# Edges of 0 and -1, a conversion that takes two rows in turns, and biases added by a one-row product

## The edit

`edge` holds 0 and -1 where it held 0 and 1. The conversion walks the two rows of its tile in turns (the row is the inner index). The masks become a logical "and" and an addition, and with the sign in `edge` the wide tiles use the weights themselves, so the negated copies and GpSimd's work on them are gone. The biases are added inside the output projection as one more matmul with a single row, where GpSimd added them to x; the subtraction that took them out of beta again is gone.

```diff
-            def add_biases(g, i):
-                if g == 0:
-                    pool.wait_ge(s_bias, 1)
-                pool.wait_ge(s_xk[g % 2], DMA * (g // 2 + 1))
-                add_to_x(g, bias_all, i).then_inc(s_xb, 1)
...
-                if u in (30, 31) and g < NG - 1:
-                    add_biases(g, u - 30)
...
-            for i in range(2):
-                add_biases(NG - 1, i)
...
-            def make_y(r):
...
-                pool.wait_ge(s_wh, r + 1)
-                nc.gpsimd.tensor_scalar(y_hi[:, at, :], w_hi[:, place_h, tiles, DV:DX], -1.0, 0.0,
-                                        ALU.mult, ALU.add).then_inc(s_yp, 1)
-                pool.wait_ge(s_wlo, r + 1)
-                nc.gpsimd.tensor_scalar(y_lo[:, at, :], w_lo[:, place_h, tiles, DV:DX], -1.0, 0.0,
-                                        ALU.mult, ALU.add).then_inc(s_yp, 1)
...
+                if kind == "Wo":
+                    pe.wait_ge(s_bias, 1)
...
-                                            start=(f == 0), stop=(f == FT - 1))
+                                            start=(f == 0), stop=(f == FT - 1 and kind != "Wo"))
+                    if kind == "Wo" and f == FT - 1:
+                        last = nc.tensor.matmul(o[:, t * F:t * F + F], ones[0:1, :], bias_all[0:1, :],
+                                                start=False, stop=True)
...
                 if jt % PT == 0:
-                    pe.wait_ge(s_yp, 2 * r + 2)
+                    pe.wait_ge(s_wh, r + 1)
+                    pe.wait_ge(s_wlo, r + 1)
...
-                    for w, y in ((w_hi, y_hi), (w_lo, y_lo)):
-                        if both:
-                            last = nc.tensor.matmul(o[:, DV:DX], edge[:, jt, (t0 + t) * P:(t0 + t + 1) * P],
-                                                    y[:, y_at(q, jt), :], start=False, stop=False,
-                                                    skip_group_check=True)
-                        else:
-                            last = nc.tensor.matmul(o[:, DV:DX], n_bufs[:, made % 4, tok], w[:, h, jt, DV:DX],
-                                                    start=False, stop=False, skip_group_check=True)
+                    rest = edge[:, jt, (t0 + t) * P:(t0 + t + 1) * P] if both else n_bufs[:, made % 4, tok]
+                    for w in (w_hi, w_lo):
+                        last = nc.tensor.matmul(o[:, DV:DX], rest, w[:, h, jt, DV:DX],
+                                                start=False, stop=False, skip_group_check=True)
...
+            def in_turns(a):
+
+                return a.rearrange("p j n -> p n j")
...
-                nc.vector.tensor_scalar(edge[:, 2 * c:2 * c + 2, g * GROUP:(g + 1) * GROUP], adj_in[:, s % 2, :, :],
-                                        0.0, None, ALU.not_equal).then_inc(s_edge, 1)
+                nc.vector.tensor_scalar(in_turns(edge[:, 2 * c:2 * c + 2, g * GROUP:(g + 1) * GROUP]),
+                                        in_turns(adj_in[:, s % 2, :, :]), 0.0, 1.0, ALU.is_equal, ALU.subtract).then_inc(s_edge, 1)
...
-                dve.wait_ge(s_bias, 1)
-                nc.vector.tensor_tensor(beta_all[:, :], beta_all[:, :], bias_all[:, :],
-                                        ALU.subtract).then_inc(s_diff, 1)
...
-                                        2 * CLIP, -CLIP, ALU.mult, ALU.add).then_inc(s_ch, 1)
+                                        -2 * CLIP, -CLIP, ALU.mult, ALU.add).then_inc(s_ch, 1)
...
-                dve.wait_ge(s_xb, 2 * g + i + 1)
+                dve.wait_ge(s_xk[g % 2], DMA * (g // 2 + 1))
...
-                                        ALU.min).then_inc(s_g, 1)
+                                        ALU.logical_and).then_inc(s_g, 1)
...
-                                            ALU.subtract).then_inc(s_n, 1)
+                                            ALU.add).then_inc(s_n, 1)
```

More of the change, by code:

```diff
@@ L53 @@
 PT = NT // 2
-WIDE = PT // 2
-WIDE_ALL = PIECES // 2
-Y_TILES = WIDE_ALL * WIDE + (PIECES - WIDE_ALL) * PT
 DMA = 16
@@ L98, in narrow_before @@
     return sum(not wide(p, jt) for p, jt in SEQ[:m])
-def y_at(q, jt):
-    return q * WIDE + jt % PT // 2 if q < WIDE_ALL else WIDE_ALL * WIDE + (q - WIDE_ALL) * PT + jt % PT
 def side_jobs():
@@ L225, in build @@
                  "parts": 1024, "ctx": 2048}
-        sizes1 = {"w_hi": H * NT * DX // 2, "w_lo": H * NT * DX // 2, "y_hi": Y_TILES * DV // 2,
-                  "y_lo": Y_TILES * DV // 2, "steps": 2 * HALF, "g": 2 * HALF, "n": 2 * HALF,
+        sizes1 = {"w_hi": H * NT * DX // 2, "w_lo": H * NT * DX // 2, "steps": 2 * HALF, "g": 2 * HALF, "n": 2 * HALF,
                   "ctx1": NT * F, "prod_b": PT * DX}
@@ L256, in build @@
         w_lo = place["w_lo"].bitcast(F16).rearrange("p (h t d) -> p h t d", h=H, t=NT)
-        y_hi = place["y_hi"].bitcast(BF16).rearrange("p (t d) -> p t d", d=DV)
-        y_lo = place["y_lo"].bitcast(F16).rearrange("p (t d) -> p t d", d=DV)
         step_bufs = place["steps"].bitcast(BF16).rearrange("p (u n) -> p u n", u=4)
@@ L306, in build @@
         s_bias = sem("biases_made")
-        s_diff = sem("beta_less_biases")
         s_wa = sem("wa_made")
         s_tt = sem("turned_copied")
-        s_xb = sem("biases_added")
         s_beta = sem("beta_added")
@@ L335, in build @@
         s_wlo = sem("w_low_made")
-        s_yp = sem("y_made")
         s_st = sem("steps_made")
@@ L539, in add_to_x @@
                                                row[:, :].unsqueeze(1).to_broadcast([P, 2, F]), ALU.add)
-            def add_biases(g, i):
-                if g == 0:
-                    pool.wait_ge(s_bias, 1)
-                pool.wait_ge(s_xk[g % 2], DMA * (g // 2 + 1))
-                add_to_x(g, bias_all, i).then_inc(s_xb, 1)
             def add_beta(g, i):
-                if g == 0:
-                    pool.wait_ge(s_diff, 1)
                 pool.wait_ge(s_rs, 2 * g + i + 1)
@@ L650, in _ @@
                     norm_factors(GT, s_ln2)
-                make_y(r)
                 if r == 0:
@@ L834, in sums1 @@
                 h = W_PIECES[r][2]
-                q, made = 2 * h + jt // PT, narrow_before(m)
+                made = narrow_before(m)
                 both = wide(p, jt)
                 if jt % PT == 0:
-                    pe.wait_ge(s_yp, 2 * r + 2)
+                    pe.wait_ge(s_wh, r + 1)
+                    pe.wait_ge(s_wlo, r + 1)
                 pe.wait_ge(s_g, m + 1)
```

## What the kernel has to compute

```python
# layer 0: softmax of its own in each of 8 chunks of 256 keys, 4 heads of 64
q, k, v = x @ Wq.T + bq, x @ Wk.T + bk, x @ Wv.T + bv      # split into heads
scores = clip(einsum('bhnd,bhjcd->bhnjc', q, kc) / sqrt(64), -10, 10)
scores = where(mask == 0, -10, scores)
ctx = einsum('bhnjc,bhjcd->bhnd', softmax(scores, -1), vc)
out = layernorm(ctx @ Wo.T + bo + x) * gamma + beta
x = layernorm(x + out)
# layer 1: graph attention, 4 heads of 64
Wh = x @ W;  e = s_src[:, :, None] + s_dst[:, None, :]
e = where(e > 0, e, 0.2 * e)
alpha = softmax(where(adj != 0, e, -inf), axis=2)
x = layernorm(x + elu(einsum('bijh,bjhd->bihd', alpha, Wh)))
```

## The kernel as it stood

| what | value |
|---|---|
| time before, median of 3 runs | 614.71 us (610.95 to 616.3) |
| the profiled execution's own time | 617.75 us |
| its span on the slowest core (core 4) | 616.0 us |
| spans of the 8 cores | 600.7 to 616.0 us |
| TensorE matmul (PE) busy | 515.4 us, 84% |
| VectorE (DVE) busy | 511.6 us, 83% |
| ScalarE (ACT) busy | 450.1 us, 73% |
| GpSimd (POOL) busy | 346.9 us, 56% |
| chain of work that ended last, by engine | PE 33%, DVE 25%, ACT 17%, issue 13%, DMA 6% |

### One profiled run, no edit

One profiled execution on the slowest core, in us unless ns is written; L12 is line 12 of the kernel. 1 busy time (PEld: TensorE's weight loads), 2 busy tenths in 40 slices (PEclk: granted clock), 3 DMA queues, 4 the chain that ended last, 5 costly groups with the idle time before them and its releaser, 6 DMA issues.

```text
span 616.0 us, 21533 instructions; the slowest of 8 cores (600.7 to 616.0 us)
## 1 busy us (share of the span) xinstructions
PE 515.4 (84%) x9166; PEld 425.8 (69%) x9166; DVE 511.6 (83%) x904; ACT 450.1 (73%) x907; POOL 346.9 (56%) x246
## 2 busy tenths in 40 slices
PE   4799798799778898988998886889777779997992
PEld 3577576567555666665786565788777679997992
DVE  1488789888989999899899983846999999996874
ACT  1387676688788987869977884457976678895694
POOL 0266455676988978889788985622755550000102
PEclk9899999999999999999999988879998998997997
DMA  7543725231223231232321005010130361310013
GB/s 187 136 89 99 161 78 137 60 116 36 70 71 104 75 99 37 72 98 78 104 64 42 3 1 103 3 36 2 31 43 3 37 156 19 38 23 17 4 38 102
DMA packets 32191, 41.13 MB, mean 67 GB/s; under 512 B 2592, under 2 KB 20704, under 8 KB 32096
## 3 DMA queue, kind: packets, MB, share of 16 engines
q1 hardware_dynamic: 31120, 38.97, 26.2%
q10 hardware_dynamic: 976, 0.79, 0.5%
HBM read 29.23 MB, written 4.23 MB: 54 GB/s over the span
## 4 chain that ended last, share of the span: by engine, by line
PE 33%; DVE 25%; ACT 17%; issue 13%; DMA 6%; SPq 3%; POOL 2%; DVEq 0%; ACTq 0%; POOLq 0%
PE ps L851 10%; DVE room L1293 8%; ACT room L936 6%; PE ps L804 6%; DVE room L1348 5%; PE ps L785 5%; PE ps L856 4%; ACT ps L970 4%; DMA room<-room 4%; ACT room L1022 2%; PE ps L686 2%; PE ps L728 2%; PE ps L860 2%; DVE room L1318 2%; DMA adj_in<-a_scratch 2%
## 5 line engine op out<-in xcount | busy, mean ns | idle before, releaser
L532 POOL TENSOR_TENSOR room<-room 128x1024 f16<-128x1024 f32 x112 | 219.5, 1969 | 96.5 <-ACT room L936 91.1
L936 ACT ACTIVATE room<-room,consts 128x1024 f32<-128x1024 f32 x128 | 148.2, 1157 | 66.8 <-DVE room L1293 65.9
L851 PE MATMUL ps<-room 128*128 128x130 bf16 (+3 forms) x2048 | 173.4, 216 | 27.5 <-DVE room L1348 14.5
L804 PEld LDWEIGHTS ps<-room 128*128 128x128 bf16 (+1 forms) x4096 | 139.3, 99 | 62.7 <-issue 43.6
L804 PE MATMUL ps<-room 128*128 128x65 bf16 (+1 forms) x4096 | 146.5, 195 | 32.3 <-DVE room L1318 26.9
L1022 ACT ACTIVATE room<-adj_in,b_step 128x1024 bf16<-128x1024 f32 (+1 forms) x144 | 142.0, 1043 | 40.3 <-DVE room L1348 34.1
L1293 DVE SCALAR_TENSOR_TENSOR room<-ps,clip_hi 128x1024 f32<-128x1024 f32 x128 | 154.8, 1210 | 11.3 <-PE ps L785 10.4
L851 PEld LDWEIGHTS ps<-room 128*128 128x128 bf16 x2048 | 132.4, 100 | 32.6 <-DVE room L1348 16.8
L785 PE MATMUL ps<-room 128*128 128x512 f16 x512 | 133.2, 383 | 10.4 <-DMA room<-room 10.4
L856 PE MATMUL ps<-room,edge 128*128 128x65 bf16 x1376 | 129.2, 197 | 3.1 <-issue 3.1
L1348 DVE TENSOR_TENSOR room<-room,edge 128x1024 bf16<-128x1024 bf16 (+1 forms) x144 | 106.6, 774 | 19.2 <-ACT room L1022 11.0
(11 more groups left out here) (125 smaller groups left out, 521.8 us busy)
## 6 DMA issues: line engine op xcount, KB each, us to landing
adj_in<-adjT SPq DMA_DIRECT2D x32, 512.0 KB, 3.9
room<-room SPq DMA_DIRECT2D x32, 128.0 KB, 2.4
adj_in<-a_scratch SPq DMA_DIRECT2D x8, 512.0 KB, 8.6
room<-room SPq DMA_DIRECT2D x32, 64.0 KB, 2.1
xk<-x SPq DMA_DIRECT2D x4, 512.0 KB, 4.2
x_scratch<-xk SPq DMA_DIRECT2D x4, 512.0 KB, 3.5
xt_wh<-x_scratch SPq DMA_DIRECT2D x1, 2048.0 KB, 10.9
xt_wh<-xT SPq DMA_DIRECT2D x3, 512.0 KB, 6.2
```

The lines of the kernel that those rows point to most:

```text
L532: nc.gpsimd.tensor_tensor(probs_lo[:, k % LOWS, :, :], probs[:, k % PROBS, :, :], probs_hi[:, k % PROBS, :, :], ALU.subtract).then_inc(s_l ...
L804: last = nc.tensor.matmul(ps[:, 4 + k % 2, t * DV:t * DV + width], p[:, slot, j, t * P:t * P + P], v[:, c, h, j, :], start=(j == 0 and t = ...
L851: last = nc.tensor.matmul(o[:, 0:DX if both else DV], g_bufs[:, m % 4, tok], w[:, h, jt, 0:DX if both else DV], start=first, stop=False, s ...
L936: nc.scalar.activation(probs[:, k % PROBS, :, :], probs[:, k % PROBS, :, :], ACT.Exp, scale=0.125, bias=consts[:, 0:1]).then_inc(s_e0, 1)
```

## On the chip

Slower: a run takes 10.1% more time than it did.

The change made the kernel slower: 675.61 us (674.35 to 688.37, 4 runs) against 613.98 us (610.95 to 616.3, 4 runs), a ratio of 1.1009 with a 95% interval of 1.0946 to 1.1072. The profiled execution took 675.27 us, with a span of 673.4 us on its slowest core. The ratio leaves out executions in which the cores of one die ran at a lower clock, such as the one of 688.37 us.

The account below looks back on a forecast made before the run. VectorE was taken to set the pace (busy 93.30 of 100 us in the first layer, 48.60 of 50 in the second). The terms -5 -3 -1 +2 = -7 us gave 608 us, range 599 to 617.

Parts of the forecast that it names:

- The step that failed: Adjacency conversion on VectorE: walked row by row in turns, about 1.1 us with little spread, so no gain.
- The way to end slower: Alternating rows double the conversion to 2.1 us, 32 times 1 us falls on VectorE, about 632 us; slower given 0.14.
- the chance of slower by over 1%: Whole kernel: slower 0.14, beside faster by over 1% 0.48 and within 1% 0.38.
- The other terms: Copies -5, bias additions -3, VectorE subtraction and waits -1, one-row products +2: together -7 us.
- The one-row products: PE gains 16 at 384 ns each, 6.1 us, of which 2 us count, since VectorE is the busier.
- These two terms of the sum: First layer: six GpSimd bias additions gone give 3 us; PE's added one-row products cost 2 us.
- The negated copies taken from GpSimd: Second layer: about a quarter of GpSimd's work; of 21 us read as masks held up on VectorE, about 5 come back.
- The logical "and" in place of the minimum: Masks: should cost what the minimum does.
- One VectorE subtraction and the waits for the copies at the start of layer 1: Removing the subtraction, and the waits at the second layer's start, gives 1 us.

## Looking back

### Why the prediction was wrong

The forecast was 608 us (599 to 617), a gain of 7; measured were 675.61 us, a loss of 62. The main cause is one clause of the change: the conversion of the adjacency that writes its two rows in turns. It took 2930 ns in the median (2715 at the shortest) where it had taken 1010 (662), 32 times on VectorE, the engine that sets the pace of layer 0. The kernel before with that walk alone took 668.45 us, 1.0896 times the time before, of 1.1009 for the whole change; the whole change with a straight walk took 616.96 us.

The step that failed was "walked row by row in turns, I expect about 1.1 us with little spread, so no gain". The 1.1 us, about one entry per ns, was given without a row for it: no conversion in the trace before hopped. Three kernels showed what it missed. With only the reading in turns the conversion took 667 ns at the shortest and the kernel 618.26 us; with only the writing in turns, 2746 ns and 675.96 us; with four entries of a row written before each hop, 661 ns and 623.87 us. So 2-byte results written one by one to alternating rows cost 2746/1024 = 2.7 ns each. How VectorE's write side comes to that figure no run here shows; runs of two entries, other distances between the rows and 4-byte results were not tried.

The way to end slower was seen and mis-sized: the prediction named a doubled conversion, 2.1 us, and 632 us. The mechanism was right, with the excess falling on VectorE nearly one for one: in layer 0 VectorE was busy 57.2 us longer, and layer 0 took 58.5 us longer. Its size was not: 3.07 us on average, almost three times the old 1.08. The 632 us also do not follow from the prediction's own numbers: 32 times 1 us on top of its 608 is 640. And the chance of slower by over 1%, given as 0.14, had no row behind it for a walk that the trace had never run.

The other terms, which together were to be -7 us, came out near +7 by the ratio of 1.0108 that the change has with a straight conversion (1.0031 to 1.0185, so 2 to 11 us):

- The one-row products were to cost 2 us of 6.1 on PE. They are 16 products of two records each, and 13.2 us; the prediction multiplied 16 by the time of one record. The 2 us assumed that VectorE is the busier, read from an average of 100 us. In the units that hold an output projection PE has no slack: it was busy 9.95 of 10 us there already before (VectorE 8.67), and each such unit took 2.69 us before and 3.42 with its product. Without the products and with a straight walk the ratio is 0.9959; with them 1.0108. By the quotient of the two, the products in place of GpSimd's bias additions cost about 9 us (an estimate from the intervals is 4 to 14); in layer 0 of the profiled executions 4.6 us of it are found, as the mean of 8 cores. These two terms of the sum were to give 3 and cost 2.
- The negated copies taken from GpSimd were to give 5 us in layer 1, because masks were held up by GpSimd. The masks' busy time hardly moved: the three groups are 94.2 + 12.4 + 31.1 = 137.7 us before and 90.3 + 12.3 + 34.8 = 137.4 after, with 4.08 us for the longest in both. That masks are held beside GpSimd's work was read rightly, but the copies had little part in it: in the trace before, the masks over 684 ns have 23.5 us above it together. Those of up to 1.1 us that run beside a copy have 2.9 us of that; the longer ones begin beside other GpSimd work, as one of 2.65 us beside a subtraction that the change keeps. As the mean of 8 cores, layer 1 took 211.8 us before and 212.9 after; in the kernel before with only the walk changed, which still has the copies, it took 210.5 us, and in the two kernels with a straight walk and no copies 207.9 and 209.1. A gain of up to some 4 us is possible and not shown. The kernel with the new edges, a straight walk and GpSimd's bias additions, whose ratio is 0.9959 (0.9920 to 0.9997), gained 2.5 us in all.
- The logical "and" in place of the minimum costs the same, as forecast: a median of 684 ns for the mask in both.
- One VectorE subtraction and the waits for the copies at the start of layer 1 were to give 1 us. From the last clip to the first mask it took 17.3 us before and 18.9 after, as the mean of 8 cores, so no gain shows there.

### What to carry to other kernels

An access pattern is part of an instruction's price: when a change alters the order in which an engine writes, take its duration from a row with that order, or hold the price open, since here the same 1024 results cost 0.66 or 2.7 us. Keep the innermost written run contiguous; with 2-byte results runs of 8 bytes were enough here, and single entries were not. And before work is moved to an engine that is "less busy", look at the stretch where it will land: an average over 100 us hid four units in each group in which PE had no slack.

### What the hardware showed unexpectedly

- Reading in turns was free and writing in turns was not: 667 ns and 2746 ns for the same 1024 entries, with rows of `edge` 4096 bytes apart. The Trainium skill's figures for a hopping destination of 4-byte words in a two-source operation (page Vector Engine (DVE) Microarchitecture Reference, section "Measured stream behaviour on trn2"), 1.71 ns per column with 4 KiB hops and 2.50 ns with steps of 24 words, are both below the 2.7 ns per 2-byte entry measured here.
- A slow VectorE instruction can hold GpSimd for nearly as long as it lasts: GpSimd's subtraction, 1.89 us in the median, took up to 4458 ns in the changed kernel, with conversions of 2715 ns and more, and up to 2408 before, and its busy time rose by 41.5 us with none of its own work changed.
- A product with a single row is not cheap: 0.62 us for two records of 256 columns at a clock of 1.00, where four records with 128 rows took 0.86 us.
